# Recurrence products from GpSimd to VectorE, chunk-wise layer norms in the first and last group, and new orders

### Which function is being tuned?

```python
def L0(features, A, ...):      # graph convolution, batch norm over all 16384 rows, ReLU, linear, batch norm
    A_norm = A + eye(n)
    A_hat = A_norm * dinv[:, None] * dinv[None, :]
    agg = einsum('nm,bmd->bnd', A_hat, features)
    h = relu(batchnorm(agg.reshape(-1, d) @ W1.T + b1, g1, be1))
    return batchnorm(h @ W2.T + b2, g2, be2)

def L1(x, adj, ...):
    h = relu(einsum('ts,bsh->bth', adj, x @ Wg0 + bg0))
    h = relu(einsum('ts,bsh->bth', adj, h @ Wg1 + bg1))
    for p in range(1, 5):      # an LSTM over windows of p nodes; its last state replaces the window's last node
        nw = T // p
        wins = h[:, :nw * p, :].reshape(B * nw, p, H)
        last = lstm_last(Wih[p - 1], Whh[p - 1], bih[p - 1], bhh[p - 1], wins)
        h = h.at[:, arange(nw) * p + (p - 1), :].set(last)
    return h
# lstm step: c = sigmoid(f) * c + sigmoid(i) * tanh(g);  h = sigmoid(o) * tanh(c)

x = layernorm(x + L0(x, adj, ...))
x = layernorm(x + L1(x, adj, ...))
```

### Which lines change?

GpSimd computes only the powers of the layer norms. All `c1`, `fc` and `lo` products run on VectorE: in a loop turn these are `c1.110`, `c1.311`, `fc.320`, `fc.441`, `lo.210`, `lo.220`, `lo.420`, `lo.430` and `lo.441`. Of the rounding copies `hi` of a loop turn ScalarE takes 10 where it took 11. In the first group's first norm and the last group's second norm, the moments are computed for each chunk of four rows and the scaling is handed out in half chunks of two rows; the last group is stored in half chunks, and `yT.1` of the first group is computed on VectorE. The step `e` of the moments has a semaphore of its own. All lists of the order are new; those of the loop turn for TensorE and VectorE are shown, and the end of VectorE's last list.

```diff
 PE_LOOP = """
-    agg1.0 agg1.1 agg1.2 agg1.3 input.310 input.311 input.320 lin1.0 lin1.1 hidden.320 norm1.0 input.321 norm1.1
-    hidden.321 lin2.0 lin2.1 input.330 hidden.330 lin1.2 agg2.0 input.331 hidden.331 lin1.3 norm1.2 input.410
-    lin2.2 agg2.1 input.411 norm1.3 input.420 lin2.3 agg2.2 hidden.420 agg2.3 input.421 hidden.421 input.110
+    agg1.0 agg1.1 agg1.2 input.310 agg1.3 input.311 input.320 lin1.0 lin1.1 hidden.320 lin1.2 input.321 norm1.0
+    hidden.321 norm1.1 lin1.3 input.330 norm1.2 hidden.330 lin2.0 input.331 hidden.331 lin2.1 norm1.3 lin2.2
+    input.410 agg2.0 agg2.1 lin2.3 input.411 input.420 agg2.2 hidden.420 agg2.3 input.421 hidden.421 input.110
     input.430 hidden.430 input.111 input.431 hidden.431 input.112 input.113 input.440 hidden.440 input.210
-    input.441 hidden.441 input.211 norm2.0 norm2.1 input.220 hidden.220 norm2.2 input.221 hidden.221 norm2.3"""
+    input.441 hidden.441 input.211 norm2.0 norm2.1 input.220 hidden.220 norm2.2 input.221 norm2.3 hidden.221"""
...
 DVE_LOOP = """
-    c1.310 Lagg1.0 Lagg1.1 h.310 hi.310 lo.310 Llin1.0 h.311 hi.311 Llin1.1 ig.320 lo.311 cell.320 sum1.0 sum1.1
-    Lagg1.2 h.320 fc.321 ig.321 cell.321 lo.320 stats1.0 stats1.1 h.321 fc.330 Llin2.0 ig.330 Llin2.1 cell.330
-    Llin1.2 lo.321 moments1.0.a h.330 Lagg1.3 hi.330 fc.331 lo.330 ig.331 cell.331 sum1.2 h.331 agg2.0 lo.331
-    c1.410 Llin1.3 Llin2.2 sum1.3 h.410 moments1.0.b c1.411 hi.410 lo.410 Llin2.3 h.411 hi.411 lo.411 ig.420
-    moments1.0.c fc.420 agg2.1 cell.420 agg2.2 moments1.0.e agg2.3 h.420 hi.420 fc.421 stats1.2 ig.421 cell.421
-    apply1.0 h.421 stats1.3 lo.421 ig.430 h.110 hi.110 fc.430 c1.111 cell.430 lo.110 moments1.1.a h.111 hi.111
-    moments1.1.b h.430 moments1.1.c ig.431 c1.112 lo.111 fc.431 cell.431 h.112 c1.113 h.431 fc.440 hi.112 h.113
-    lo.431 ig.440 lo.112 cell.440 lo.113 h.440 c1.210 lo.440 ig.441 h.210 cell.441 sum2.0 sum2.1 moments1.1.e
-    stats2.0 h.441 c1.211 stats2.1 h.211 fc.220 hi.211 moments2.0.a lo.211 ig.220 moments2.0.b sum2.2 moments2.0.c
-    cell.220 stats2.2 h.220 apply1.2 fc.221 moments2.0.e ig.221 sum2.3 stats2.3 cell.221 moments2.1.a moments2.1.b
-    moments2.1.c h.221 hi.221 lo.221 moments2.1.e apply2.2 apply2.3"""
+    Lagg1.0 c1.310 Lagg1.1 h.310 hi.310 lo.310 c1.311 Lagg1.2 Llin1.0 ig.320 h.311 fc.320 hi.311 lo.311 cell.320
+    Llin1.1 Lagg1.3 sum1.0 fc.321 h.320 ig.321 cell.321 Llin1.2 sum1.1 lo.320 h.321 stats1.0 sum1.2 hi.321 ig.330
+    lo.321 fc.330 cell.330 stats1.1 h.330 Llin1.3 moments1.0.a fc.331 ig.331 cell.331 lo.330 Llin2.0 h.331 Llin2.1
+    moments1.0.b sum1.3 lo.331 c1.410 Llin2.2 stats1.2 h.410 c1.411 moments1.0.c agg2.0 lo.410 Llin2.3 h.411
+    stats1.3 agg2.1 fc.420 hi.411 lo.411 ig.420 agg2.2 cell.420 agg2.3 h.420 ig.421 hi.420 fc.421 cell.421 lo.420
+    moments1.0.e apply1.0 c1.110 moments1.1.a apply1.1 h.421 h.110 moments1.1.b ig.430 fc.430 lo.421 cell.430
+    hi.110 c1.111 h.430 h.111 hi.430 hi.111 ig.431 lo.110 c1.112 fc.431 lo.111 cell.431 lo.430 c1.113 h.431 hi.431
+    h.112 fc.440 moments1.1.c h.113 ig.440 lo.112 cell.440 lo.431 moments1.1.e lo.113 h.440 c1.210 fc.441 hi.440
+    ig.441 lo.440 cell.441 h.210 hi.210 h.441 lo.210 c1.211 sum2.0 sum2.1 h.211 stats2.0 lo.441 stats2.1 fc.220
+    moments2.0.a ig.220 moments2.0.b cell.220 lo.211 sum2.2 h.220 moments2.0.c stats2.2 sum2.3 stats2.3
+    moments2.0.e moments2.1.a fc.221 moments2.1.b ig.221 moments2.1.c cell.221 lo.220 h.221 hi.221 moments2.1.e
+    lo.221 apply2.2 apply2.3"""
...
 DVE_LAST = """
...
+    cell.421+ lo.441 sum2.1 h.421+ fc.430+ stats2.1 lo.421+ ig.430+ cell.430+ moments2.0.a sum2.2 fc.431+ h.430+
+    ig.431+ cell.431+ lo.430+ moments2.0.b moments2.0.c h.431+ sum2.3 fc.440+ ig.440+ lo.431+ cell.440+
+    moments2.0.e stats2.2 h.440+ stats2.3 lo.440+ ig.441+ fc.441+ moments2.1.a cell.441+ sum2.0+ moments2.1.b
+    stats2.0+ h.441+ moments2.1.c moments2.0+.a sum2.1+ lo.441+ moments2.0+.b stats2.1+ moments2.0+.c sum2.2+
+    moments2.1+.a stats2.2+ moments2.1+.b moments2.1.e moments2.0+.e moments2.1+.c moments2.2+.a sum2.3+
+    moments2.2+.b stats2.3+ moments2.2+.c moments2.3+.a moments2.3+.b moments2.1+.e moments2.3+.c apply2.2
+    moments2.2+.e apply2.3 moments2.3+.e apply2.6+ apply2.7+"""
 POOL_FIRST = """
-    moments1.0-.d moments1.1-.d c1.110 moments1.0.d lo.210 moments1.1.d lo.220"""
+    moments1.0-.d moments1.1-.d moments1.2-.d moments1.3-.d moments1.0.d moments1.1.d"""
 POOL_LOOP = """
-    c1.311 fc.320 moments1.0.d lo.420 c1.110 lo.430 fc.441 moments1.1.d lo.210 lo.441 moments2.0.d lo.220
-    moments2.1.d"""
+    moments1.0.d moments1.1.d moments2.0.d moments2.1.d"""
 POOL_LAST = """
-    c1.311 fc.320 c1.110 lo.210 lo.220 lo.420 c1.311+ fc.320+ fc.321+ lo.430 fc.441 lo.420+ lo.441 lo.421+
-    moments2.0.d fc.440+ moments2.1.d lo.441+ moments2.0+.d moments2.1+.d"""
+    moments2.0.d moments2.1.d moments2.0+.d moments2.1+.d moments2.2+.d moments2.3+.d"""
 
 
 AWAY = {
-    "c1": {"p": {"110", "311", "311+"}},
-    "fc": {"p": {"320", "320+", "321+", "440+", "441"}},
-    "hi": {"a": {"113", "210", "220", "320", "321", "321+", "330+", "331", "411+", "420+", "421", "421+", "430", "431", "431+", "440", "441", "441+"}},
-    "lo": {"p": {"210", "220", "420", "420+", "421+", "430", "441", "441+"}},
+    "c1": {},
+    "fc": {},
+    "hi": {"a": {"112", "113", "211", "220", "310+", "320", "320+", "330", "330+", "331", "331+", "410", "421", "421+", "430+", "431+", "440+", "441", "441+"}},
+    "lo": {},
+    "x1h": {},
+    "x1l": {},
     "agg1": {"a": {0, 1, 2, 3}},
     "lin1": {"a": {0, 1, 2, 3}},
     "lin2": {"a": {0, 1, 2, 3}},
-    "apply1": {"a": {1, 3}},
-    "apply2": {"a": {0, 1}},
+    "apply1": {"a": {"0-", "1-", 2, 3, "3-", "4-", "6-"}},
+    "apply2": {"a": {0, "0+", 1, "1+", "2+", "3+", "4+", "5+"}},
 }
...
-        STAGES = "abce"
+        STAGES = "abc"
         LAST_STAGE = len(STAGES)
...
+        def by_chunk(t, g):
+
+            return g == (0 if t == "x" else GROUPS - 1)
+
+        def moments_before(t, g):
+            return 2 * g + (2 if t == "x" and g > 0 else 0)
+
...
+        def moment_rows(t, g, h):
+            n = CB if by_chunk(t, g) else HALF
+            return slice(h * n, (h + 1) * n)
...
+        def rows(t, g, i):
+
+            n = CB // 2 if by_chunk(t, g) else CB
+            return i * n, n
...
 
             def store(g):
                 for j in range(GCH):
-                    sp.wait_ge(*chunk_done("apply2", o_s, g, j))
-                    sp.dma_start(out[:, g * GC + j * CH:g * GC + (j + 1) * CH], x1[:, g % 3, cols(j)]).then_inc(stored[j], 16)
+                    w = CH // (2 if late(g) else 1)
+                    for i, (s, n) in enumerate(apply_done("apply2", o_s, g, j)):
+                        sp.wait_ge(s, n)
+                        at = j * CH + i * w
+                        sp.dma_start(out[:, g * GC + at:g * GC + at + w], x1[:, g % 3, at:at + w]).then_inc(stored[j], 16)
 
...
-                        pe.wait_ge(yT_a, chunk_no(g, j))
+                        if (g, j) == (0, 1):
+                            pe.wait_ge(yT_d, 1)
+                        else:
+                            pe.wait_ge(yT_a, chunk_no(g, j) - (g > 0 or j > 1))
...
             def moments(t, g, h, stage, st_s, mv_s):
 
-                some = slice(h * HALF, (h + 1) * HALF)
+                some = moment_rows(t, g, h)
                 mean_e, m2_e, mean_o, m2_o = (lst[t][:, some, k] for k in (1, 2, 4, 5))
-                diff, m2, mean, sq, ve, rs, nmr = (lmv[t][:, g % 2, k, some] for k in range(7))
+                diff, m2, mean, sq, ve = (lmv[t][:, g % 2, k, some] for k in range(5))
                 if stage == "a":
-                    dve.wait_ge(st_s, chunk_no(g, 2 * h + 1))
+                    dve.wait_ge(st_s, chunk_no(g, h if by_chunk(t, g) else 2 * h + 1))
                     v.tensor_tensor(diff, mean_e, mean_o, ALU.subtract)
...
-            def norm_apply(t, g, o, y, j, mv_s, o_s):
-                dve.wait_ge(mv_s, moments_no(g, j // 2, LAST_STAGE))
-                for b in range(CB):
-                    at, k = slice(b * P, (b + 1) * P), j * CB + b
+            def shifts(t, g, h, e_s):
+
+                some = moment_rows(t, g, h)
+                dve.wait_ge(rs_p[t], moments_before(t, g) + h + 1)
+                v.tensor_tensor(lmv[t][:, g % 2, 6, some], lmv[t][:, g % 2, 2, some], lmv[t][:, g % 2, 5, some],
+                                ALU.mult).then_inc(e_s, 1)
+
+            def norm_apply(t, g, o, y, i, e_s, o_s):
+                k0, nk = rows(t, g, i)
+                dve.wait_ge(e_s, shifts_no(t, g, k0 // CB))
+                for k in range(k0, k0 + nk):
+                    at = slice(k * P, (k + 1) * P)
                     last = v.tensor_scalar(o[:, at], y[:, at], lmv[t][:, g % 2, 5, k:k + 1], lmv[t][:, g % 2, 6, k:k + 1],
                                            ALU.mult, ALU.add)
...
+                    elif kind == "yT":
```

(110 more changed lines are left out.)

99 lines of the change are left out of this document (37 added, 62 removed).

### Where does the old version spend its time?

One profiled execution on the slowest core, in us unless ns is written; L12 is line 12 of the kernel. 1 busy time (PEld: TensorE's weight loads), 2 busy tenths in 40 slices (PEclk: granted clock), 3 DMA queues, 4 the chain that ended last, 5 costly groups with the idle time before them and its releaser, 6 DMA issues.

```text
span 771.6 us, 15048 instructions
## 1 busy us (share of the span) xinstructions
PE 736.1 (95%) x5415; PEld 490.1 (64%) x5415; DVE 686.2 (89%) x1750; ACT 659.7 (85%) x1374; POOL 178.4 (23%) x151
## 2 busy tenths in 40 slices
PE   8999999788999999999999999999999999999992
PEld 7665444354677667756766686668656866656782
DVE  3999988689799999999999999999999999888698
ACT  4999799279789988989898989888988898798785
POOL 3654000111302330233024201411241133100123
PEclk9999999999999999999999999999999999999997
DMA  7442000110100030003000300020002000000002
GB/s 256 135 132 65 1 1 0 55 56 1 55 1 1 1 110 2 2 1 110 2 1 1 110 1 2 14 97 1 1 15 96 3 1 29 28 1 1 1 2 109
DMA packets 16057, 28.97 MB, mean 38 GB/s; under 512 B 2288, under 2 KB 3440, under 8 KB 15728
## 3 DMA queue, kind: packets, MB, share of 16 engines
q1 hardware_dynamic: 15984, 28.02, 11.1%
HBM read 19.62 MB, written 8.39 MB: 36 GB/s over the span
## 4 chain that ended last, share of the span: by engine, by line
PE 51%; DVE 23%; ACT 20%; issue 4%; POOL 1%; DVEq 0%; ACTq 0%; POOLq 0%
PE ps L523 49%; ACT gbuf_x L777 5%; ACT gbuf_y L777 5%; DVE z L990 3%; ACT z L777 3%; DVE lst_y L961 3%; ACT gbuf_x L790 2%; DVE z L1075 2%; PE ps L666 2%; ACT z L803 1%; DVE cell_x L1015 1%; DVE gbuf_x L1009 1%; DVE gbuf_x L1022 1%; DVE gbuf_x L1004 1%; ACT z L790 1%
## 5 line engine op out<-in xcount | busy, mean ns | idle before, releaser
L523 PE MATMUL ps<-z,W 128*128 128x256 f16 (+2 forms) x1872 | 310.0, 317 | 6.5 <-DVE z L1031 6.1
L523 PEld LDWEIGHTS ps<-z,W 128*128 128x128 f16 x1872 | 178.5, 98 | 110.1 <-DVE z L1031 9.0
L777 ACT ACTIVATE gbuf_x<-ps,gbias 128x512 f32<-128x512 f32 (+2 forms) x194 | 119.3, 668 | 4.3 <-PE ps L523 4.2
L777 ACT ACTIVATE gbuf_y<-ps,gbias 128x256 f32<-128x256 f32 (+1 forms) x252 | 114.2, 501 | 8.4 <-PE ps L523 8.3
L523 PE MATMUL ps<-hst_y,W 128*128 128x256 f16 (+1 forms) x840 | 114.5, 286 | 0.0
L777 ACT ACTIVATE z<-ps,gbias 128x336 f32<-128x336 f32 (+2 forms) x178 | 91.7, 577 | 11.6 <-PE ps L523 11.3
L523 PEld LDWEIGHTS ps<-hst_y,W 128*128 128x128 f16 x840 | 81.7, 98 | 21.1 <-DVE hst_y L1031 0.5
L1112 POOL TENSOR_TENSOR lmv_x<-lmv_x,minus_half 128x8 f32<-128x8 f32 x16 | 29.8, 1862 | 173.2 <-DVE lmv_x L981 173.2
L523 PE MATMUL ps<-hst_x,W 128*128 128x512 f16 (+2 forms) x312 | 60.8, 343 | 0.3 <-DVE hst_x L1031 0.2
L523 PE MATMUL ps<-z,hst_x 128*128 128x512 f32 x128 | 55.2, 593 | 1.1 <-ACT z L757 1.1
L862 DVE SCALAR_TENSOR_TENSOR z<-ps,z 128x512 f16<-128x512 f32 x64 | 43.2, 685 | 12.5 <-ACT z L820 7.1
(11 more groups left out here) (160 smaller groups left out, 1411.3 us busy)
## 6 DMA issues: line engine op xcount, KB each, us to landing
gbuf_y<-in_xn_dram SPq DMA_DIRECT2D x32, 256.0 KB, 2.7
z<-in_xn_dram SPq DMA_DIRECT2D x32, 256.0 KB, 3.5
out_dram<-z SPq DMA_DIRECT2D x32, 256.0 KB, 2.0
gbuf_x<-in_WihT_dram SPq DMA_DIRECT2D x1, 1024.0 KB, 5.1
gbuf_x<-in_WhhT_dram SPq DMA_DIRECT2D x1, 1024.0 KB, 7.3
hst_x<-in_W1T_dram SPq DMA_DIRECT2D x1, 128.0 KB, 2.2
hst_x<-in_W2T_dram SPq DMA_DIRECT2D x1, 128.0 KB, 2.9
wg<-in_Wg_dram SPq DMA_DIRECT2D x2, 64.0 KB, 2.5
```

The costliest lines, as they stand in the source:

```text
L523: return pe.matmul(o, w, m, start=start, stop=stop, skip_group_check=True)
L777: a(gate_buf(u, q), gate_bank(g, u, q), ACT.Tanh if q == "g" else ACT.Sigmoid, bias=gbias[:, at:at + 1], scale=scale).then_inc(g_a[t], 1)
```

### How long did it take before?

| | |
|---|---|
| time, median of 3 | 773.71 us |
| time of the profiled execution | 773.39 us |
| its span | 771.6 us |
| TensorE busy | 736.1 us (95%) |
| VectorE busy | 686.2 us (89%) |
| ScalarE busy | 659.7 us (85%) |
| GpSimd busy | 178.4 us (23%) |
| chain that ended last | PE 51%, DVE 23%, ACT 20%, issue 4%, POOL 1% |
| one 512-column operation on VectorE, mean | 0.69 us |
| one power of a half group on GpSimd, mean | 1.86 us (first norm), 1.79 us (second norm) |

### What did the forecast say?

TensorE was taken as the bound where the change acts, VectorE close behind. From 773.7 us it took off 1 (loop), 1.5 (first group) and 0.7 (end), giving 770.5 us, range 763 to 779.

### Faster or slower?

Faster: a run takes 1.0% less time than it did.

| | before | after |
|---|---|---|
| time, median | 773.68 us (4 runs, 772.61 to 775.87) | 766.22 us (4 runs, 764.9 to 766.86) |
| ratio to before | | 0.990 (95% interval 0.9878 to 0.9922) |
| span of the profiled execution | 771.6 us | 763.9 us |
| TensorE busy | 736.1 us | 732.8 us |
| VectorE busy | 686.2 us | 699.7 us |

What follows compares the result with a forecast made beforehand.

Steps and rivals of the forecast that it cites:

- TensorE's busy time as the floor of one plain turn: Loop: TensorE, busy 73.8 of a 74.60 us turn with its work unchanged, was taken as the bound.
- The turn would stay between 74.2 and 75.2 us, worth nothing to 2 us over six turns.: Loop: expected length of a turn, about nothing to 2 us gained over six turns.
- The 0.8 us named as the most that a turn can lose: Loop: most a turn can lose with TensorE's work unchanged, about 5 us in six turns.
- VectorE would need 73.2 us of a turn.: Loop: nine moved products cost VectorE some 4.1 us, a copy 0.3 us, some 1 us returns; still under TensorE.
- Contention was a refund of 1 us.: Loop: remainders on VectorE took 0.51 us possibly hindered by GpSimd, 0.42 us undisturbed; some 1 us comes back.
- The first group would gain 1 to 2 us.: First group: chunk-wise norms bring first products forward and GpSimd is free for powers; 1 to 2 us gained.
- VectorE's extra work, as the prediction had it: First group: more work on VectorE there gives back part of what the chunk-wise norms gain; not sized separately.
- The end would gain little.: End: fewer last scaling rows gain, four more products on a full VectorE cost; little gained.
- Its two terms, 1 us gained and 1 to 1.5 us lost: End: last scaling rows cut from eight to four, about 1 us gained; four more VectorE products, 1 to 1.5 us.
- The way to the other side, two engines at 98% with VectorE as the bound, 779 us.: Whole kernel: no room for waits, each turn and the end grow by 1 us, 779 us; slower had chance 0.25.

### Why the prediction came out right, and which of its terms were off

The prediction put the gain at 3.2 us (770.5 us); it was 7.5 us (766.2 us). Its direction was right, and its range of 763 to 779 us was wide enough for a loop that it had valued at 1 us and that gave 6.4 us over the five turns that can be cut out. What the prediction gave as the loop's mechanism, TensorE's busy time as the floor of one plain turn, does not yield 6.4 us, so that the time fell within the range is in part luck.

The main cause of the measured gain is that a turn of the loop fell from 74.6 us (75.6 us in two of the five) to 73.7 us, under new lists and a new division of work together. Three things are shown. First, the lists: with the products on VectorE, a turn took 76.3 us in the old lists (kernel 783.7 us) and 73.7 us in the new ones (766.2 us), so without new lists the move loses. Second, the long turns: there VectorE waited 1.0 us for a GpSimd product, TensorE then waited 1.0 us more, and neither wait is left after the change. Third, GpSimd's place beside the new lists: products on GpSimd that nobody needs lengthen a turn by 4.7 us and VectorE's busy time in it by 4.8 us. In the old lists GpSimd's products stretched VectorE's work by about 1.1 us in a plain turn; the new lists fill VectorE to 71.9 of 73.7 us, and the turn holds only while GpSimd leaves it alone.

What the new lists would give with the products still on GpSimd is less clear. The one run of it took 78.2 us per turn and 793.3 us in all, but 2.3 us of that turn are a wait of TensorE for a remainder (the float16 rest of `h`) that GpSimd's list had put behind a power of the layer norm, while its input had been ready for 5.3 us. A better order for GpSimd was not run, so it is open whether the new lists alone would have gained.

- **The turn would stay between 74.2 and 75.2 us, worth nothing to 2 us over six turns.** This is the term that was mis-sized. The turn measured 73.7 us, and five turns gave 6.4 us. (By its own bounds six turns would give between 2.4 us gained and 3.6 us lost.) Two things were missed. The 0.8 us named as the most that a turn can lose rested on TensorE's busy time of 73.8 us as a floor; with the same matmuls it was busy 73.4 us after. And the prediction looked at one plain turn; two of the turns before took 75.6 us. In each of them one product of eight columns on VectorE, 0.16 us as a rule, took 1.17 or 1.16 us, because a remainder of GpSimd (1.16 us) had started some 0.01 us before it; in a plain turn the two started just as close, VectorE's took 0.16 us and GpSimd's 1.80 us. After the change none of these products is longer than 0.17 us.
- **VectorE would need 73.2 us of a turn.** It needed 71.9 us, 1.9 us more than before and not 3.3 us. About 1.1 us of stretched instructions came back (24 products of 256 columns and 8 of eight columns, counts times the difference of the means), near the 1 us of the prediction; the durations of all VectorE instructions of a turn add up to 83.1 us before and 86.8 us after, so 3.7 us net, but half of that lies in overlaps of one instruction's end with the next one's start. VectorE was idle 4.6 us of a turn before and 1.7 us after, so more of its instructions now follow each other directly. The prediction counted too little overlap.
- **Contention was a refund of 1 us.** That was right for this pair of kernels and hid the larger quantity: what GpSimd's products cost depends on what stands beside them in VectorE's list, about 1.1 us per plain turn in the old lists, 4.8 us in the new ones.
- **The first group would gain 1 to 2 us.** It gained 1.2 us. With moments per half group and all else as after, it took 64.8 us and not 62.3 us, so in the profile the moments per chunk are worth 2.5 us and the other changes in that group cost 1.3 us. That this cost is VectorE's extra work, as the prediction had it, is not shown: with the old lists and the products on VectorE the first group took 64.8 us (granted clock 0.97) or, with the products later in the list, 63.0 us (granted clock 1.00), against 63.5 us before.
- **The end would gain little.** Its two terms, 1 us gained and 1 to 1.5 us lost, add up to nothing or a loss, while the sum takes off 0.7 us for it without a working. It gained about 0.1 us in the profile, once 0.9 us are taken off for the loop turn in the same stretch. From the cut between the fifth and the sixth turn to the end of VectorE's last scaling it took 179.1 us and not 182.0 us, but then 4.9 us and not 3.0 us passed to the end. Storing whole chunks again shortened this to 4.1 us in one profile and did not move the time.
- **The way to the other side, two engines at 98% with VectorE as the bound, 779 us.** With the new lists it did not come. With the old lists and the products on VectorE the time did come: 783.7 us, and 782.2 us with the products placed later in the list. But VectorE was busy 72.7 of 76.3 us there (95%), so waits between the engines made it and not VectorE's load alone. VectorE at 98% (76.75 of 78.37 us) came only with needless products on GpSimd. The condition of that rival is thus the lists, and the prediction had no row by which to judge new lists; its range covered it.

Also not shown is which of the three new lists, TensorE's, ScalarE's or VectorE's, removes the 2.35 us per turn that TensorE stands idle in the old lists under the new division of work. No run exchanged one list alone, and the copies `hi` that changed engine and the separate semaphore of the moments' last step were not tried by themselves.

### What carries over to other kernels?

An operation moved between GpSimd and VectorE can't be costed by its own two durations. Look in the timeline at what VectorE runs beside GpSimd: here operations with two inputs in the on-chip memory, a rounding copy and a scaling were stretched until GpSimd's product had ended (0.42 us became 0.83 us, the copy's 0.42 us 1.41 us), while statistics and operations on the accumulators kept their length. And in a kernel whose engines run fixed lists, TensorE's at 95% and more, judge a new division of work together with lists made for it: here the division alone was 1.2% slower, the lists alone (in the one order tried for GpSimd) 2.3% slower, and both together 1.0% faster. When one half is tested alone, look at the longest wait of the test first; it can come from the order in which the test places the work.

### What did the runs show of the hardware that was not expected?

The power of eight columns on GpSimd behaves otherwise than its products. In the run with products on GpSimd that nobody needs, four operations of VectorE with two inputs each started inside one power and kept their usual lengths, while the power took 2.02 us instead of 1.64 us:

```profile
410.52 2.02 POOL L1180 TENSOR_TENSOR lmv_x<-lmv_x,minus_half 128x8 f32<-128x8 f32 x1 [5.45 <-DVE lmv_x L1033]
...
410.96 0.42 DVE L1067 TENSOR_TENSOR gbuf_y<-gbuf_y 128x256 f32<-128x256 f32 x1
...
411.30 0.68 DVE L1089 TENSOR_TENSOR z<-z 128x512 f16<-128x512 f32 x1
...
411.90 0.41 DVE L1073 TENSOR_TENSOR cell_y<-gbuf_y 128x256 f32<-128x256 f32 x1
...
412.24 0.41 DVE L1089 TENSOR_TENSOR hst_y<-z,hst_y 128x256 f16<-128x256 f32 x1
```

For this instruction the trace does not agree with the rule of the Trainium skill ("SBUF — State Buffer", section "Who interferes with whom") that the second one waits for the whole of the first; here the measurement decides. The four powers of a turn stayed on GpSimd at no cost to VectorE that shows: after the change no instruction of VectorE in the turn that was read is over 0.1 us longer than is usual for its form.

GpSimd's own durations hold waits too: its remainder of 256 columns took 0.67 us at its shortest and 1.34 us on the mean of one group before the change, which the prediction took for its speed; the one of 512 columns took 1.16 us or, where VectorE's eight columns and a product of 512 came between, 1.80 us.

A long wait costs TensorE twice. In the kernel after, 16 transposing matmuls took 1.22 us at full clock, and the same 16 took 1.93 us behind a wait of 3.01 us near the end, at a granted clock of 0.50, the level of 1.2 GHz. The first 16 stood behind a wait of 0.94 us, and the clock had not fallen:

```profile
750.10:752.00 1.90, 1.89 (x16) 1.68 (x16) 1.73 (x11) 1.90 (x7) 1.46 (x2) 0.50 0.12 46
745.80:747.10 1.30, 1.21 (x16) 1.08 (x16) 1.30 (x7) 0.17 (x2) 0.00 (x0) 1.00 0.00 0
```
